# The middle piece of the value split made as two pieces, in a fused attention and feed-forward kernel

### What does this kernel compute?

```python
q = einsum('bsd,hpd->bhsp', x, q_w);  k = einsum('bsd,hpd->bhsp', x, k_w)
xv = einsum('bsd,hedp->bshep', x, v_w)             # 8 heads x 8 experts
v = einsum('bshep,bshe->bhsp', xv, gate_v)         # gated sum of the experts
att = softmax(einsum('bhqp,bhkp->bhqk', q, k) * SCALE)
ctx = einsum('bhqk,bhkp->bqhp', att, v)
out = einsum('bshep,hepd->bsd', ctx[..., None, :] * gate_o[..., None], o_w)
```

### What was edited?

The pieces are tiles 0 to 3, 4 and 5, 6, and 7, where they were 0 to 3, 4 to 6, and 7. On ACT the split of tiles 4 and 5 stands behind the exponentials of tile 5, and on DVE behind the maxima and the merge of tile 6, both in the value and score stage. The split of tile 6 alone stands where that of tiles 4 to 6 stood. `context` has one more wait: tile 4 waits for piece 1, tile 6 for piece 2, tile 7 for piece 3.

```diff
-        PIECES = [slice(0, GT), slice(GT, TB - 1), slice(TB - 1, TB)]
+        PIECES = [slice(0, GT), slice(GT, TB - 2), slice(TB - 2, TB - 1), slice(TB - 1, TB)]
...
 # ACT
                             if t == GT - 1:
                                 split_values(h, b, 0)
+                            if t == TB - 3:
+                                split_values(h, b, 1)
...
                             if u == LAG + 1:
-                                split_values(h, b, 1)
+                                split_values(h, b, 2)
...
                             if u == TB:
-                                split_values(h, b, 2)
+                                split_values(h, b, 3)
...
 # DVE
                             if (kind, t) == ("values", GT):
                                 split_values(h, b, 0)
+                            if (kind, t) == ("scores", TB - 2):
+                                split_values(h, b, 1)
...
                             if u == LAG + 2:
-                                split_values(h, b, 1)
+                                split_values(h, b, 2)
                             if u == TB:
-                                split_values(h, b, 2)
+                                split_values(h, b, 3)
```

### What does the profiler show before the change?

The page is one execution under the profiler, slowest core; times in us unless marked ns, Lnnn a source line. Parts: engine busy times, 40 slices in busy tenths (PEclk is TensorE's granted clock), DMA queues, the critical chain, the costliest instruction groups (busy, mean ns, idle before and its releaser), DMA issues. The chain is left out here.

```text
span 1420.4 us, 19787 instructions
## 1 busy us (share of the span) xinstructions
PE 1308.7 (92%) x6922; PEld 1090.3 (77%) x6922; DVE 985.7 (69%) x1981; ACT 673.7 (47%) x1321; POOL 754.8 (53%) x631
## 2 busy tenths in 40 slices
PE   8159999999999999999999999999999999658898
PEld 7138787888888888888888787878888887556788
DVE  4967676767676777777676767676868577469852
ACT  4004363636363646454554545454646445235542
POOL 3400414223666667576857675767476878843300
PEclk9569999999999999999999999999999999877989
DMA  6132011221554456354726372637264953220000
GB/s 180 53 107 78 31 38 52 78 94 61 148 126 105 104 135 169 62 137 101 189 42 172 67 195 36 179 61 199 38 169 88 268 77 60 30 71 1 16 15 31
DMA packets 166373, 137.14 MB, mean 97 GB/s; under 512 B 12644, under 2 KB 161412, under 8 KB 166276
## 3 DMA queue, kind: packets, MB, share of 16 engines
q1 hardware_dynamic: 126852, 91.81, 20.9%
q0 software_dynamic: 39424, 44.07, 17.6%
HBM read 74.98 MB, written 60.82 MB: 96 GB/s over the span
## 5 line engine op out<-in xcount | busy, mean ns | idle before, releaser
L901 POOL DMA_INDIRECT acc<-out_sorted,slot x224 | 346.1, 1545 | 66.2 <-issue 64.1
L1341 DVE SCALAR_TENSOR_TENSOR part_v<-pair,gates_v,part_v 128x128 f32<-128x128 f32 x768 | 216.8, 343 | 140.9 <-ACT part_v L1191 140.9
L887 POOL DMA_INDIRECT ctx_sorted<-rows,slot x224 | 217.6, 971 | 153.1 <-DVE rows L1403 87.5
L1367 DVE TENSOR_TENSOR attnT_lo<-turn,attnT_hi 128x512 fp32r<-128x512 f32 x256 | 174.9, 688 | 64.0 <-ACT attnT_hi L1215 61.9
L1191 ACT ACTIVATE part_v<-pair,gates_v 128x128 f32<-128x128 f32 x256 | 81.7, 364 | 280.8 <-PE pair L980 280.8
L1215 ACT ACTIVATE attnT_hi<-turn 128x512 fp32r<-128x512 f32 x256 | 151.3, 598 | 77.4 <-PE turn L1023 72.9
L980 PE MATMUL pair<-wv_lo,yT_hi 128*128 128x512 f32 x512 | 162.5, 399 | 0.0
L980 PE MATMUL pair<-wv_hi,yT_hi 128*128 128x512 f32 x512 | 162.1, 398 | 0.0
L980 PE MATMUL pair<-wv_hi,yT_lo 128*128 128x512 f32 x512 | 161.1, 396 | 0.0
L1023 PEld LDWEIGHTS turn<-ident,attn 128*128 128x128 f32 x1024 | 125.5, 140 | 34.8 <-DVE attnT_lo L1367 5.2
L1023 PE MATMUL turn<-ident,attn 128*128 128x128 f32 x1024 | 151.5, 273 | 0.0
(11 more groups left out here) (287 smaller groups left out, 2935.0 us busy)
## 6 DMA issues: line engine op xcount, KB each, us to landing
out_sorted<-attn SPq DMA_DIRECT2D x70, 512.0 KB, 5.2
sorted_ctx<-ctx_sorted SPq DMA_DIRECT2D x70, 256.0 KB, 4.3
raw<-in_L_ffn_v_w_dram SPq DMA_DIRECT2D x16, 512.0 KB, 5.4
raw<-in_L_ffn_o_w_dram SPq DMA_DIRECT2D x8, 1024.0 KB, 9.7
ctx_sorted<-zeros SPq DMA_DIRECT2D x2, 2560.0 KB, 13.0
ctx_sorted<-rows,slot POOLq DMA_INDIRECT x224
acc<-out_sorted,slot POOLq DMA_INDIRECT x224, 3.9
acc<-in_x_dram SPq DMA_DIRECT2D x4, 512.0 KB, 5.3
```

Source lines behind the costliest of these rows:

```text
L887: nc.gpsimd.indirect_dma_start(out=ctx_sorted[h % 2], out_offset=bass.IndirectOffsetOnAxis(ap=slot[:, s, h, b * TB + t:b * TB + t + 1], ax ...
L901: nc.gpsimd.indirect_dma_start(out=acc[:, n, :], out_offset=None, in_=out_sorted[h % 2], in_offset=bass.IndirectOffsetOnAxis(ap=slot[:, s, ...
L1341: ins = nc.vector.scalar_tensor_tensor(out=part_v[:, n % RING, j, :], in0=value_banks(t)[:, e * P:(e + 1) * P], scalar=gates_v[:, n, h, e: ...
L1367: nc.vector.tensor_tensor(attnT_lo[:, u % PT, :], bank_of(turn, n), f32(attnT_hi[:, u % PT, :]), ALU.subtract).then_inc(turn_done, 1)
```

### What were the times without the change?

| what | before |
| --- | --- |
| median of three runs | 1422.19 us (1420.12 to 1423.38) |
| the profiled execution's own time | 1422.2 us |
| its span in the profile | 1420.4 us |
| PE busy | 1308.7 us (92%) |
| DVE busy | 985.7 us (69%) |
| ACT busy | 673.7 us (47%) |
| POOL busy | 754.8 us (53%) |

### Faster or slower?

Run time stayed within half a per cent, down by 0.23%.

| what | before | after |
| --- | --- | --- |
| median of 16 runs | 1421.45 us (1420.12 to 1424.17) | 1418.15 us (1414.85 to 1421.73) |
| ratio to before | | 0.9977, 95% interval 0.9968 to 0.9986 |
| the profiled execution's own time | 1422.2 us | 1415.45 us |
| its span in the profile | 1420.4 us | 1413.7 us |
| PE busy | 1308.7 us | 1308.1 us |

What follows compares the result with a forecast made beforehand. PE was taken to bound the attention, waiting for val_lo in 15 stages; 15 times 0.60 to 0.74 us gives 9 to 11 us, likeliest 10, so 1412.2 us, range 1408.5 to 1416.5 us.

Steps and rivals of the forecast that it cites:

- the price of the split that stays behind: Turn stage: tile 6 alone still costs DVE 0.28 to 0.80 us, against 1.40 us for tiles 4 to 6.
- nothing else would take the gain back: Whole stage: nothing else is at its limit that would take back the 9 to 11 us.
- PE's wait for the values' low part goes: Context matmuls: the wait for val_lo at tiles 4 to 6 goes, 11.0 us over 15 stages, 0.73 us each.
- PE would gain what DVE gains, not what the wait row shows: Turn stage: with tile 6 at 0.80 us DVE gains 0.60 us, and PE then 0.6 us rather than 0.73.
- The 0.80 us: Turn stage: upper price of DVE's split of tile 6 alone, from one-tile operations there; DVE then gains 0.60 us.
- the two-tile split costs PE nothing: Score stage, between tile 6's merge and tile 7's maxima: 0.42 us on DVE, covered by 0.42 us idle behind.
- The way to a slower kernel: Two-tile split takes 0.93 us, turned units 0.5 us late, PE waits 0.9 us in 16 stages: 1425.5 us; slower: 0.04.

Runs made afterwards that it cites:

- the last kernel: Changed kernel, first seven heads: ACT rounds the next weights from turn 9 instead of 4, DVE makes output gates at turn 14; 1406.25 us, ratio 0.9888.

### Why was the prediction wrong in size?

The forecast was 1412.2 us, 10 us faster than the 1422.19 us then known; the kernel came to 1418.15 us, 3.3 us faster than before's 1421.45 us. The direction was right. The step that failed is the price of the split that stays behind, and with it the statement that nothing else would take the gain back.

**The main cause.** DVE's split of tile 6, left alone in the turn stage (where PE transposes the attention in 16 units, or turns), was priced at 0.28 to 0.80 us from two operations nearby, without a look at GpSimd, and it took 1.14 us. GpSimd had begun a 1.29 us subtraction of the next weights 0.29 us earlier, and the split ended 0.14 us after that instruction did: most of its time was a hold. Dropping tiles 4 and 5 from this place shortened it only from 1.40 to 1.14 us, by 0.26 us, about what two tiles cost unheld (0.55 us for three and 0.28 us for one, in the first stage, where GpSimd has no weights to subtract). PE's start times in one stage give the same: from the third unit's transposes to the eleventh's it took 10.63 us before (602.48 to 613.11) and 10.35 us after (600.23 to 610.58). 15 stages times 0.28 us are 4.2 us, as the traces have between the first and the last split of the values (1053.0 and 1048.8 us). Where nothing is held, in the first of the 16 stages, the change gained 0.18 us: from the seventh unit's transposes to the eighth's 1.30 us before (141.64 to 142.94) and 1.12 us after (141.12 to 142.24). So the size of the piece was worth that little, and what PE lost beyond it in the other 15 stages was the hold.

The Trainium skill has the rule in "SBUF — State Buffer", section "Who interferes with whom": a VectorE instruction with two SBUF inputs contends with a GpSimd instruction that reads SBUF; the lock on the shared port pair is exclusive, and the order of issue decides which of the two is blocked. The runs agree: with GpSimd's subtractions cut into quarters in their old places the split fell to 0.31 us and the kernel to 1410.28 us, which lies in the range that was forecast for the change alone. The gated sums beside the split, which read one of their two tensors from PSUM, stayed at 0.34 us while GpSimd worked.

**That PE's wait for the values' low part goes** was right: 11.0 us over 15 stages disappeared from PE's waits. In its place came 5.8 us of waiting for the turned units (the transposed attention that DVE splits), since DVE was delayed almost as long as before and the turned units stand behind the split in its list.

**That PE would gain what DVE gains, not what the wait row shows**, was right as a mechanism, and the size failed with the term above: 0.26 us of DVE and 0.28 us of PE a stage, where 0.60 us were put down as the least. The 0.80 us, taken from the merge of tile 7 nearby as the worst case for one tile, was no property of the operation. It was set by what was left of another GpSimd instruction when the merge was issued; the same merge took 1.26 us when the split was moved out of GpSimd's way.

**That the two-tile split costs PE nothing** was right: 0.42 us as estimated, in a gap of 0.42 us. The way to a slower kernel, this split slowed to 0.93 us, did not happen; GpSimd subtracts nothing while it runs.

**That nothing else would take the gain back** was wrong in the same way. The collision is passed on. With the split of tile 6 one turn earlier it took 0.28 us, the merge of tile 7 took 1.26 us, and the kernel 1419.12 us. With GpSimd's subtractions five turns later both were fast, and DVE's product of the output gates, 16 elements a row, took 1.06 us instead of 0.17; the kernel came to 1421.80 us, as time was lost behind the attention too. Only with GpSimd's subtractions later and the output gates behind them, in the first seven of the eight heads, was none of the three held there: 1406.25 us, 11.9 us below the change alone.

Nor was a new piece needed for the gain: the kernel before, with its split of three tiles one turn earlier, took 1416.77 us.

### What carries over to other kernels?

When one operation takes 0.28 us in one stage and 0.80 or 1.40 us in another, look at what the other engines run at that moment before giving it a price; a longer duration can be a wait that no list of waits shows, and making the operation smaller takes off only its own work (0.26 us of 1.40 for two thirds of the data). Read the stage where the suspect is silent: here the first stage of the trace before already had the unheld 0.55 us. Moving the held operation alone can pass the hold to the next one. Against such a hold, shorter instructions on the engine that blocks, or a schedule in which the two never meet, gained 8 to 12 us more than shrinking the held operation had (1410.28 and 1406.25 us against 1418.15 us).

### What did the runs show that was not expected?

Cutting GpSimd's subtraction of 512 columns into four of 128 cost GpSimd 31% more time (6.91 us for four such blocks instead of 5.27) and made the kernel 7.9 us faster than the change alone. A DVE operation on 16 elements a row was held as long as one on 128: it took 1.06 us instead of 0.17, and the split of tile 6 1.14 us instead of 0.28.

The wait row of PE understated the loss: its 11.0 us are 0.73 us a stage, while PE's context matmul started 0.97 us later than at its own pace (1.33 us behind the transposes instead of 0.36), and smaller delays without a row followed behind the merge. After the change the row's 5.8 us are 0.39 us a stage. The start times show it whole: from the third unit's transposes to the eleventh's in one middle stage PE took 10.63 us before, 10.35 us after the change, and 9.45 us with GpSimd's subtractions and the output gates moved apart (594.66 to 604.11). So 1.18 and 0.90 us had been lost in that stretch of a stage. That is why the last kernel was 14.4 us shorter between the first and the last split of the values (1053.0 to 1038.6 us), more than the 11.0 us of the wait row.
